# Picking rows of small tables on VectorE and TensorE, and new loads of w0, w1 and w2, at the start of an xDeepFM-style kernel

## What was changed

For the first batch tile, 12 of the 20 small tables are no longer gathered. They are loaded as lines (125 partitions, 8 or 10 rows each), TensorE spreads the ids over partitions, VectorE compares them with the line numbers, TensorE multiplies the lines with the resulting zeros and ones, and ScalarE copies the rows into `emb`. w0a and w0b go to SBUF, are added there, are stored once doubled, and reach `w0_sb` by 16 transfers in place of 31. w1 and w2 are read from the inputs, with a small wrapped copy in DRAM for the last partitions. The top-layer loads move to SyncE's queue behind the x0 loads, and the first phase no longer waits for w2 or the top layers. GpSimd takes 2 products of layer 1 of the first side, late in it.

```diff
...
-        return {(1, A): 0, (1, Bs): 5, (2, A): 3, (2, Bs): 3}[layer, side]
+        return {(1, A): 2, (1, Bs): 5, (2, A): 3, (2, Bs): 3}[layer, side]
...
+LATE_AT = (10, 12)
...
+        at = POOL_AT[share] if (i, layer) != (0, 1) or side else LATE_AT
+        while pool and at[share - len(pool)] == k:
...
-FIRST_GROUPS = (range(0, 16), range(16, 28), range(28, 32))
...
+PICKED = ((21, 22, 23, 24), (25, 26, 27, 29), (30, 31, 17, 18))
+PICKS = ((0, 0), (0, 1), (0, 2))
+LINES, MOST = 125, 10
+MATCHES = 10
+GATHERED = [[m for m in range(M) if m not in [t for j, g in PICKS if j == i for t in PICKED[g]]] for i in range(NT)]
...
+        flat = x0rep[:].rearrange("p g s c -> p g (s c)")
+        lines_end = sum(map(len, PICKED)) * MOST * D
+        lines = flat[0:LINES, 1, 0:lines_end].rearrange("p (t c) -> p t c", c=MOST * D)
+        def match(count):
+            k = count % MATCHES
+            at = (2, k * MOST * P) if k < 6 else (1, lines_end + (k - 6) * MOST * P)
+            return flat[0:LINES, at[0], at[1]:at[1] + MOST * P].rearrange("p (j b) -> p j b", b=P)
...
+        w0a_sb, w0b_sb = [z[:, n, 0:TILES0 * H].rearrange("p (t k) -> p t k", t=TILES0) for n in range(2)]
...
+        def load_lines(queue, g):
+            for t, m in enumerate(PICKED[g]):
+                queue.dma_start(lines[:, g * 4 + t, 0:per_line(m) * D],
+                                tables[m].rearrange("(p j) d -> p (j d)", p=LINES)).then_inc(lines_in[g], 16)
...
-            for twice, src in ((w0a_twice, w0a), (w0b_twice, w0b)):
-                for n in range(2):
-                    sp.dma_start(twice[:, n, :], src.rearrange("(q r) t k -> q (r t k)", q=P // M)
-                                 ).then_inc(w0_twice, 16)
...
-            sp.wait_ge(w0_twice, 64)
+            for dst, src in ((w0a_sb, w0a), (w0b_sb, w0b)):
+                sp.dma_start(dst, src).then_inc(w0ab_in, 16)
+            load_lines(sp, 2)
+            sp.wait_ge(w0_summed, 2)
+            for n in range(2):
+                sp.dma_start(w0_twice[:, n, :].rearrange("q (r t k) -> q r t k", r=M, t=TILES0), w0a_sb).then_inc(w0_twice_in, 16)
+            sp.wait_ge(w0_twice_in, 32)
...
-                    for dst, twice in ((w0_sb, w0a_twice), (w0b_sb, w0b_twice)):
-                        if shift == M // 2 and dst is w0b_sb:
-                            continue
-                        rows = twice[q].rearrange("n (r t k) -> (n r) t k", r=M, t=TILES0)[start:start + M, t, :]
-                        tiles = dst[r::PER_GROUP, 0:TILES0:TILES0 - 1, :] if shift % 2 == 0 else dst[r::PER_GROUP, 1:3, :]
-                        sp.dma_start(tiles, rows.rearrange("(g e) k -> g e k", e=2)).then_inc(w0_in, 16)
+                    rows = w0_twice[q].rearrange("n (r t k) -> (n r) t k", r=M, t=TILES0)[start:start + M, t, :]
+                    tiles = w0_sb[r::PER_GROUP, 0:TILES0:TILES0 - 1, :] if shift % 2 == 0 else w0_sb[r::PER_GROUP, 1:3, :]
+                    sp.dma_start(tiles, rows.rearrange("(g e) k -> g e k", e=2)).then_inc(w0_in, 16)
...
-                sp.wait_ge(gathered_first[g], 16 * len(group))
-                save_x0(0, group[0], group[-1] + 1, group[0], saved_first[g])
-                if g == 0:
-                    save_x0(0, 0, X_ROWS - M, M, saved_first[g])
-            for g in range(len(FIRST_GROUPS)):
-                sp.wait_ge(saved_first[g], 32 if g == 0 else 16)
+            sp.wait_ge(gathered_first[0], 16 * len(FIRST_GATHERS[0]))
+            save_x0(0, 0, 16, 0, saved_first)
+            save_x0(0, 0, X_ROWS - M, M, saved_first)
+            sp.wait_ge(picked_out, 2)
+            save_x0(0, 21, 28, 21, saved_first)
+            sp.wait_ge(picked_out, 3)
+            sp.wait_ge(gathered_first[1], 16 * len(FIRST_GATHERS[1]))
+            save_x0(0, 16, 21, 16, saved_first)
+            save_x0(0, 28, 32, 28, saved_first)
+            sp.wait_ge(saved_first, 16 * FIRST_SAVES)
             load_side(0, A)
+            sp.wait_ge(picked, len(PICKS))
             load_side(0, Bs)
...
             for i in range(1, NT):
                 turn = (i + 1) // 2
-                sp.wait_ge(gathered[i % 2], 16 * M * turn)
+                sp.wait_ge(gathered[i % 2], 16 * sum(len(GATHERED[j]) for j in range(i, 0, -2)))
+                if i == 1:
+                    sp.wait_ge(picked_out, len(PICKS))
...
                 for m in group:
                     gather(0, m, gathered_first[g])
...
-            for m in range(M):
+            for m in GATHERED[1]:
                 gather(1, m, gathered[1])
...
-            pe.wait_ge(w1_in, 64)
-            pe.wait_ge(gathered_first[-1], 16 * len(FIRST_GROUPS[-1]))
-            keep_busy(8, acc[:, ACCS - 1, :])
-            pe.wait_ge(w0_ready, 1)
-            pe.wait_ge(top_in, 16 * N_TOP_LOADS)
-            pe.wait_ge(w2_in, 64)
+            def spread_ids(q):
+                i, g = PICKS[q]
...
+                    pe.wait_ge(ids_cast, i + 1)
+                if q >= 2:
+                    pe.wait_ge(matched, 4 * (q - 1))
+                for t, m in enumerate(PICKED[g]):
+                    at = q % 2 * COLS + t * P
+                    op = pe.matmul(xk[0:LINES, 1, at:at + P], ids_f[:, i, m:m + 1].to_broadcast([P, LINES]), ident_f[:],
+                                   start=True, stop=True)
+                op.then_inc(spread, 1)
+            def pick(q):
+                i, g = PICKS[q]
+                bank = acc[:, 1 + q % 2, :]
+                pe.wait_ge(lines_in[g], 16 * len(PICKED[g]))
+                pe.wait_ge(matched, 4 * (q + 1))
+                if q >= 2:
+                    pe.wait_ge(picked_out, q - 1)
+                for j in range(MOST):
+                    for t, m in enumerate(PICKED[g]):
+                        last = per_line(m) - 1
+                        if j > last:
+                            continue
+                        wide = 2 * D if j < last else D
+                        op = pe.matmul(bank[t * Q:t * Q + wide, 0:P], lines[:, g * 4 + t, j * D:j * D + wide],
+                                       match(4 * q + t)[:, j, :], start=(j == 0), stop=(j == last))
+                op.then_inc(picked, 1)
+            def turn_picked(q):
+                pe.wait_ge(picked_copied, q + 1)
+                pe.matmul(acc[:, 1 + q % 2, P:P + 4 * D], picked_sb[:, q % 2, :], spread_d[:], start=True, stop=True
+                          ).then_inc(turned, 1)
+            pe.wait_ge(constants, 2)
+            spread_ids(0)
+            spread_ids(1)
+            for q in range(len(PICKS)):
+                pick(q)
+                if q + 2 < len(PICKS):
+                    spread_ids(q + 2)
+                turn_picked(q)
+            pe.wait_ge(w1_in, 16 * 12)
+            pe.wait_ge(gathered_first[-1], 16 * len(FIRST_GATHERS[-1]))
+            keep_busy(4, top)
+            pe.wait_ge(w0_in, 16 * 16)
+            pe.wait_ge(w0d_in, 16)
             for n, (i, layer, side) in enumerate(PHASES):
                 w = {0: w0_sb, 1: w1_sb, 2: w2_sb}[layer]
...
+                if (i, layer, side) == (0, 2, A):
+                    pe.wait_ge(w2_in, 16 * 12)
...
-                        keep_busy(2 if k < 2 else 0, acc[:, ACCS - 1, :])
+                        keep_busy(2 if k < 2 else 0, top)
...
-            for long, src, done in ((w1_long, w1, w1_long_in), (w2_long, w2, w2_long_in)):
-                for odd in range(2):
...
-                        rows = src[odd * H:(odd + 1) * H, 0:count, :].rearrange("p t k -> p (t k)")
-                        act.dma_start(bass.AP(long, (odd * 3 * H * LONG + t) * H,
-                                              [[LONG * H, H], [H * LONG * H, 3], [1, count * H]]),
-                                      rows.unsqueeze(1).to_broadcast([H, 3, count * H])).then_inc(done, 16)
-            def load_w(dst, long, done):
+            def make_wrap(wrap, src, done):
+                for at, t in ((0, TILES - WRAP // 2), (WRAP // 2, 0)):
+                    act.dma_start(bass.AP(wrap, at * H, [[WRAP * H, P], [1, WRAP // 2 * H]]),
+                                  src[:, t:t + WRAP // 2, :].rearrange("p t k -> p (t k)")).then_inc(done, 16)
+            def load_w(dst, src, tiles, done, pieces):
...
-                for turn in range(TURNS):
+                for turn, lo, hi, h, t in pieces:
                     for odd in range(2):
-                        src = bass.AP(long, (odd * 3 * H + turn * Q) * LONG * H,
-                                      [[PER_GROUP * LONG * H + H, GROUPS], [LONG * H, PER_GROUP], [1, half * H]])
                         at = turn * SLOTS + odd * half
-                        act.dma_start(dst[:, at:at + half, :].rearrange("p t k -> p (t k)"), src).then_inc(done, 16)
+                        rows = bass.AP(src, ((odd * H + h) * tiles + t) * H,
+                                       [[(PER_GROUP * tiles + 1) * H, hi - lo], [tiles * H, PER_GROUP], [1, half * H]])
```

(193 more changed lines are left out.)

## The computation

```python
# B=1024 rows, M=32 tables, D=16; 32 tables of 1000 to 125000 rows
e = stack([tbl_m[ids[:, m]] for m in range(32)], axis=1)          # x0: (1024, 32, 16)
x0 = xk = e
for W in (W0, W1, W2):                                            # (32, 32, 64), (32, 64, 64), (32, 64, 64)
    xk = relu(einsum('bmd,bhd,mhk->bkd', x0, xk, W))
    outs.append(sum(xk, axis=2))
h = concatenate([outs (192 columns), dense_ctx (16)], axis=1)
h = maximum(h @ W_top1 + b_top1, 0); h = maximum(h @ W_top2 + b_top2, 0)
y = h @ W_top3
```

## Baseline

| what | value |
| --- | --- |
| median of three runs (range) | 686.37 us (685.97 to 686.63) |
| the profiled execution: time, span | 683.34 us, 681.5 us |
| TensorE matmul busy | 587.5 us (86%) |
| VectorE busy | 556.6 us (82%) |
| GpSimd busy | 515.8 us (76%) |
| ScalarE busy | 350.1 us (51%) |
| DMA | 98.70 MB, mean 145 GB/s |

### One profiled run, no edit

The page is one execution under the profiler, slowest core; times in us unless marked ns, Lnnn a source line. Parts: engine busy times, 40 slices in busy tenths (PEclk is TensorE's granted clock), DMA queues, the critical chain, the costliest instruction groups (busy, mean ns, idle before and its releaser), DMA issues.

```text
span 681.5 us, 8369 instructions
## 1 busy us (share of the span) xinstructions
PE 587.5 (86%) x2992; PEld 197.5 (29%) x2992; DVE 556.6 (82%) x519; ACT 350.1 (51%) x537; POOL 515.8 (76%) x374
## 2 busy tenths in 40 slices
PE   0041537899999998999999999999999999999998
PEld 0010101122223422343224322432234233433444
DVE  1000206998999999999999999999999999999993
ACT  0000106555557656666567546754675467656851
POOL 6777710296898889888998898889888988766770
PEclk9996757999999998999999999999999999999999
DMA  8507999985002998289919990899279935993000
GB/s 254 154 13 133 224 227 165 269 189 125 5 3 28 219 235 193 25 200 222 228 16 192 221 236 11 156 232 236 50 130 241 218 84 110 245 229 76 1 1 0
DMA packets 89387, 98.70 MB, mean 145 GB/s; under 512 B 60834, under 2 KB 67363, under 8 KB 89331
## 3 DMA queue, kind: packets, MB, share of 16 engines
q1 hardware_dynamic: 77058, 90.12, 59.8%
q0 software_dynamic: 8192, 2.11, 3.1%
q10 hardware_dynamic: 4096, 5.95, 2.8%
HBM read 95.00 MB, written 7.61 MB: 151 GB/s over the span
## 4 chain that ended last, share of the span: by engine, by line
DVE 29%; PE 25%; issue 6%; ACT 1%; DVEq 1%
DVE z L760 27%; PE acc L529 22%; DVE row_sums L742 2%; PE top L446 1%; DVEq L758 1%; PE acc L525 1%; ACT xk L615 1%; ACT xk L590 0%; PE top L437 0%; PE top L434 0%; PE acc L486 0%; ACT xk L608 0%; PE xk L474 0%; PE xk L466 0%; PE top L423 0%
## 5 line engine op out<-in xcount | busy, mean ns | idle before, releaser
L760 DVE TENSOR_TENSOR z<-xk,x0rep 128x1024 f32<-128x1024 f32 x462 | 527.9, 1211 | 64.3 <-ACT xk L599 32.3
L529 PE MATMUL acc<-z,w_sb 128*64 128x512 f32 x1848 | 446.1, 603 | 36.2 <-DVE z L760 26.0
L412 POOL TENSOR_TENSOR z_pool<-x0rep,xk_copy 128x1024 f32<-128x1024 f32 x114 | 271.0, 2379 | 81.2 <-ACT xk_copy L626 45.7
L366 POOL DMA_INDIRECT emb<-tbl,idx x256 | 244.7, 956 | 68.5 <-issue 63.4
L529 PEld LDWEIGHTS acc<-z,w_sb 128*64 128x64 f32 x1848 | 124.7, 137 | 325.6 <-issue 197.2
L615 ACT ACTIVATE xk<-xk_copy 32x1024 f32<-32x1024 f32 x128 | 130.5, 1019 | 95.7 <-DVE z L760 82.0
L529 PE MATMUL acc<-z_pool,w_sb 128*64 128x512 f32 x456 | 117.3, 593 | 0.0
L626 ACT ACTIVATE xk_copy<-acc 64x512 f32<-64x512 f32 x128 | 75.2, 587 | 2.4 <-PE acc L529 1.2
L423 PE MATMUL acc<-w_sb 128*64 128x512 f32 x48 | 19.1, 801 | 55.1 <-issue 55.1
L608 ACT ACTIVATE xk<-lay 128x1024 f32<-128x1024 f32 x16 | 16.5, 1028 | 84.7 <-DVE z L760 34.2
L529 PEld LDWEIGHTS acc<-z_pool,w_sb 128*64 128x64 f32 x456 | 32.3, 137 | 62.3 <-issue 58.8
(11 more groups left out here) (40 smaller groups left out, 101.7 us busy)
## 6 DMA issues: line engine op xcount, KB each, us to landing
x0rep<-x_rows SPq DMA_DIRECT2D x128, 512.0 KB
lay<-x_rows SPq DMA_DIRECT2D x32, 512.0 KB
emb<-tbl,idx POOLq DMA_INDIRECT x256
w_long<-w ACTq DMA_DIRECT2D x4, 768.0 KB
squares<-x_rows SPq DMA_DIRECT2D x16, 128.0 KB
x_rows<-emb SPq DMA_DIRECT2D x7, 256.0 KB
x_rows<-emb SPq DMA_DIRECT2D x9, 128.0 KB
w_sb<-w_long ACTq DMA_DIRECT2D x8, 128.0 KB
```

The costliest lines, as they stand in the source:

```text
L366: pool.indirect_dma_start(out=emb[:, i % 2, m, :], out_offset=None, in_=tables[m], in_offset=bass.IndirectOffsetOnAxis(ap=idx[:, i, m:m + ...
L412: pool.tensor_mul(z_pool[:, (count - 1) % POOL_RING, :], x0rep[:, g % X0_GROUPS, slot, :], xk_copy[:, side, :]).then_inc(z_pool_ready, 1)
L529: mm = pe.matmul(bank[c * H:(c + 1) * H, :], w[:, tile, :], src[:, c * COLS:(c + 1) * COLS], start=(k == 0), stop=last)
L760: dve.tensor_mul(z[:, (count - 1) % RING, :], xk[:, bank, :], src).then_inc(z_ready, 1)
```

## Forecast, written ahead of the run

The start was taken to shift the end, with VectorE and TensorE nearly full after 110 us. x0 loads 16 to 23 us earlier, plus possibly half the phase 0 stall, gave 30 us saved: 656 us, range 634 to 673.

## On the chip

Slower: a run takes 1.3% more time than it did.

The changed kernel is slower: 694.39 us (693.46 to 697.58, 9 runs) against 686.37 us (684.1 to 690.81, 10 runs), a ratio of 1.0127 with a 95% interval of 1.0103 to 1.015. The profiled span is 692.8 us.

A forecast was written before the change was run, and what follows sets the result against it.

The forecast's parts named there:

- The new w0 loads: Start of the kernel, SyncE's queue: sixteen loads at 0.7 to 1.5 us each, from about 15 us, ending at 28 to 38.
- the start's two chains: Ahead of the x0 loads at 61.20 us: GpSimd's 32 gathers until about 41.5, SyncE's 31 w0 loads until 54; both shortened.
- a shift of the start goes to the end almost one for one: After 110 us VectorE is busy 38.56 of 40 us, TensorE 37.05, so time saved or lost at the start shifts the end.
- the end of the picking at 30 to 37 us: Before the x0 stores: comparisons of some 15 us, about 110 small matmuls and ScalarE copies; x0 loads then start at 38 to 45.
- The strongest way to the other side: At the start, some 250 picking matmul records meet the issue stall, 0.3 us more each, ending 75 us late: about 700 us.
- the 47.6 us between the x0 loads and VectorE's return: Phase 0, 61.20 to 108.78 us, waiting on TensorE: if the stall stays, saving near 20 us; if half goes, 30 to 40.

## Afterwards

### Why the prediction was wrong

The forecast was 656 us (634 to 673) with 0.9 for faster; measured were 694.39 us, 1.27% slower than the 686.37 us of the kernel before.

**The main cause.** The picking puts 250 matmul records of TensorE (two for each fp32 matmul) ahead of the x0 stores, in a stretch in which GpSimd issues 52 gathers without a break. After 58 matmul records TensorE then does only 20 in 52.9 us, up to 3.0 us apart, at granted clock 1.00 (2.4 GHz) and with the DMA engines busy for 0.14 of the time. The picked rows are complete at 90.0 us, and the x0 loads start at 93.39 us instead of 61.20. With the 52 gathers left out and their rows filled with a constant the kernel took 634.04 us, and the picking was over at 27.3 us. With GpSimd kept as busy by writing constants in their place it took 634.38 us. With the 32 gathers of tile 1 alone moved behind the picking it took 671.58 us.

**What held.** The new w0 loads were issued from 18.35 to 35.82 us, where 28 to 38 us was forecast for their end, and in the kernel before the issue of 31 loads had lasted until 54 us. With the picking undone alone the kernel took 673.62 us, 1.6% below the kernel before: the step that the start's two chains can be shortened, and that this reaches the end, was right. That a shift of the start goes to the end almost one for one was right too: from VectorE's return to the end of the profiled span the kernel before took 572.7 us, the changed one 575.5, and the changed one without the picking 572.6. It holds only as long as no series of gathers is left for the later phases: with the tile 1 gathers held until phase 0 was done, phase 0 of the kernel before ended 32 us earlier and the time stayed at 686.27 us.

**The step that failed: the end of the picking at 30 to 37 us.** It was summed from durations of instructions, as if TensorE could take them as fast as they run. The sum was sound for a free TensorE (27.3 us without gathers), but it came to 90.0 us. The profile before had the warning, matmuls that the prediction read as up to 2.8 us apart (the rows have up to 3.0) with "issue" as their reason, and the sum used it for the stretch behind the x0 loads only. The prediction named the x0 loads filling the DMA engines beside that stall, and not the gathers. That was the wrong neighbour: in the kernel before with the tile 1 gathers held until phase 0 was done, phase 0's result was taken at 74.58 instead of 106.43 us under the same loads.

**The strongest way to the other side** was named, the picking's matmul records meeting that stall, and it is what happened. It put the cause with the loads of tables and weights, and they don't make the stall: with the gathers left out and these loads kept it was gone. Its price was 0.3 us for each of about 250 records, together 75 us; in fact 58 were free, 20 cost most of 53 us, and nearly all of the rest ran free once the gathers were over, so that the picking ended 53 to 60 us behind the forecast. That its 700 us came close to 694.39 us is in part luck. The chance of 8 in 100 for slower was too low, since nothing in the profile said that the stall needed the x0 loads.

**Given back later.** The prediction left half or all of the 47.6 us between the x0 loads and VectorE's return. It fell to 23.9 us, about half, but not because the start was less crowded: all gathers were over by then. The kernel before with its tile 1 gathers held back needed 20.9 us for the same stretch. That 23.7 us of gain pays for most of the 32.2 us by which the loads came later; without it the kernel would have been far slower.

The Trainium skill, page "Runtime: NRT & Kernel Launch", section "Instruction fetch mechanics", says that each sequencer fetches its coming instructions over a DMA queue of its own, and calls the cost at a block's boundary mostly hidden. The traces don't show such a fetch holding TensorE up: from 15.7 to 78.75 us of the changed kernel no packet ran on the queues that the profile names "instruction", while TensorE did 30 matmul records, up to 3.0 us apart. The first packet came after 88 records, and with the gathers left out after 81. So TensorE came slowly to instructions whose loading doesn't appear in that time. Shown is that the indirect DMAs cause the stall; by what path they do stays open.

### What to carry to other kernels

Before work is moved from GpSimd's gathers to another engine, look at what that engine does while the gathers run: idle marked "issue" between short instructions is a price for every instruction put there, whatever its own duration. A series of 20 to 50 gathers without a break is best kept away from the stretch in which other engines have many instructions on the critical path; moved as a whole it takes the stall along: the changed kernel with its tile 1 gathers moved behind the picking still gained (671.58 us), the kernel before with them moved behind phase 0 gained nothing (686.27 us). Undo each part of a mixed change by itself: here the rest of the change alone was worth 1.6%, and the picking hid it.

### What the runs showed of the hardware

- An unbroken series of indirect DMAs on GpSimd (one each 1.25 us) slows TensorE to as little as one matmul record in 2.8 to 3.0 us, but not at once. TensorE first did 58 matmul records in the changed kernel, and in the kernel before 50, though there it began them 41 us after the first gather; with the picking undone they were 46. So it isn't a fixed time after the series starts.
- The stall outlasts the last gather: by 5.1 us with tile 1's gathers left out, and 5.8 us in the changed kernel, both with nearly idle DMA engines. Where x0 loads filled them it was longer: 7.5 us to ScalarE's return with tile 1's gathers behind the picking, 13.9 us with the picking undone, 19.0 us in the kernel before (87.41 to 106.43). The loads don't cause the stall, but they may lengthen its end; no run varied them alone.
- VectorE and ScalarE may be held too, and SyncE's queue: the issue of the same 16 w0 loads took 17.47 us in the changed kernel and 10.95 us without the 52 gathers. With the series beside phase 1, VectorE's products came up to 11 us apart, and with tile 1's gathers behind the picking ScalarE took a finished bank 20 us late. The trace calls these waits "remote" or "issue" and doesn't say which engine of a pair was late.
- From 140 us on, where short groups of gathers alternate with GpSimd products of 2.4 us, TensorE is busy 537.09 of 552 us. Whether the breaks or the small number per stretch is what helps wasn't tried.
